# Seven normalizations: from quarters of four tiles scaled by one engine to quarters shared by two

## The chip, the cores and the metric

The kernel runs on one core of a Trainium2 chip. The core has five engines that run side by side, each through its own list of instructions: TensorE (PE) for matmuls and transposes, VectorE (DVE), ScalarE (ACT), GpSimd (POOL) and SyncE (SP), which issues DMAs. They wait for one another through semaphores. PSUM is the memory that PE writes its results to, in banks of 512 columns; SBUF is the main working memory. The metric is the device time of one execution in microseconds (us). Of the kernel before there are three timed runs: 1271.68, 1272.85 and 1272.95, with a median of 1272.85. A separate, profiled execution gave the trace that is read here.

## The reference

A stack of four transformer layers on an activation of 8 x 256 tokens x 128 channels. Each layer normalizes, then adds an attention and a mixture of experts, both fed by the normalized activation:

```python
xn = _layernorm(x, axis=-1)          # (x - mean) / sqrt(var + 1e-5), no weights
x = x + attention_l(xn) + experts_l(xn)
```

Layer 2 normalizes `xn` once more inside its attention, by its root mean square alone (`x * rsqrt(mean(x*x) + 1e-6) * g_ln`), and layer 3 has two more layer norms with weights inside its expert block, `(x - m) * rsqrt(v + eps) * w + b`. That makes seven normalizations in all, and everything behind each of them needs all of its result.

## The kernel before

The 2048 tokens lie in SBUF as 16 tiles (`TILES`) of 128 tokens x 128 channels, tokens on the partitions. The program is a list of 21 phases, one after the other. Every phase ends in `fence` (line 275): PE, DVE, ACT and POOL each drain, count `phase_end` up and wait until all four have. So no engine starts the next phase before the slowest has ended this one.

Seven phases are normalizations (numbered norm 1 to norm 7 here, in order). Norm 1 starts right after the setup, norm 4 is the one without a mean (`rms`), norms 6 and 7 have weights and biases, norm 4 a weight alone (`affine`). All have the same three parts:

* `norm_dve` (line 285) takes the statistics of the 16 tiles and forms the inverse root `rs` and the shift `ve` in a chain of small steps with one step on ACT (line 351). The last of these, line 319, counts `dve_out` up. Then DVE scales its eight tiles (line 326, in norm 4 line 324), one instruction per tile.
* `norm_act` (line 347) waits for line 319 and scales the other eight tiles (line 358, in norm 4 line 356).
* `norm_pe` (line 375) transposes all 16 tiles in order, with one transpose per tile (line 382). The 16 tiles are four quarters of four; quarter `q` goes into PSUM bank `q` of `ring`, and its last transpose counts `pe_out` up.

Which engine scales what goes by quarters: ACT has quarters 0 and 2, DVE has 1 and 3. PE waits ahead of each quarter for the last of its four tiles. Behind their scalings, ACT copies the transposed quarters 0 and 2 from PSUM to `xT` (lines 368 to 372) and DVE copies quarters 1 and 3 (`copy_T`, lines 341 to 345). These copies wait for `pe_out`. The order on every engine is that of the code; nothing is scheduled by a tool. `c` holds how often each semaphore has been counted up so far, so that each wait is for a constant.

What follows a normalization differs: norms 1, 2 and 7 are followed by the router of an expert block (`route_pe`, line 979), norm 3 by the choice of tokens in layer 2 (`top`, line 1620), norm 4 by the relative attention, norm 5 by a short folding of weights and then an attention, and norm 6 by an attention (its first matmuls are line 408).

Of the kernel before, what the change touches and what calls it, by code (L numbers as in the profile page):

```python
# [55 lines left out]
def build(nc, packs, x_in, out, sorted_in, sorted_out, stop=99):  # L56
    with ExitStack() as ctx:
# [3 lines left out]
        def sem(name):  # L61
            return ctx.enter_context(nc.semaphore(name))
# [66 lines left out]
        dve_out = sem("dve_out")  # L129
        act_out = sem("act_out")  # L130
# [154 lines left out]
        def norm_dve(dve, own, c, src, dst, rms, eps, affine):  # L285
            g = nc.vector
            for t in range(TILES):
                own.inc(g.bn_stats(stats[:, t, :], src[:, t, :]))
            own.wait(dve)
            for t in range(TILES):  # L290
                own.inc(g.bn_aggr(mv[:, t, :], stats[:, t, :]))
            own.wait(dve)
            if rms:
                own.inc(g.tensor_tensor(nt[:, :], mv[:, :, 0], mv[:, :, 0], ALU.mult))
                own.wait(dve)
                own.inc(g.tensor_tensor(nt[:, :], nt[:, :], mv[:, :, 1], ALU.add))
                own.wait(dve)
                g.tensor_scalar(ve[:, :], nt[:, :], eps, None, ALU.add).then_inc(dve_out, 1)
            else:
                g.tensor_scalar(ve[:, :], mv[:, :, 1], eps, None, ALU.add).then_inc(dve_out, 1)  # L300
            c["dve_out"] += 1
            dve.wait_ge(act_out, c["act_out"] + 1)
            c["act_out"] += 1
            own.inc(g.reciprocal(rs[:, :], sd[:, :]))
            own.wait(dve)

            own.inc(g.tensor_tensor(nt[:, :], ve[:, :], rs[:, :], ALU.mult))
            own.wait(dve)
            own.inc(g.tensor_tensor(nt[:, :], nt[:, :], rs[:, :], ALU.mult))
            own.wait(dve)  # L310
            own.inc(g.tensor_scalar(nt[:, :], nt[:, :], -0.5, 1.5, ALU.mult, ALU.add))
            own.wait(dve)
            own.inc(g.tensor_tensor(rs[:, :], rs[:, :], nt[:, :], ALU.mult))
            own.wait(dve)

            if not rms:
                own.inc(g.tensor_tensor(nt[:, :], mv[:, :, 0], rs[:, :], ALU.mult))
                own.wait(dve)
            g.tensor_scalar(ve[:, :], nt[:, :], -1.0, None, ALU.mult).then_inc(dve_out, 1)
            for t in range(TILES):  # L320
                if t // 4 % 2 == 0:
                    continue
                if rms:
                    ins = g.tensor_scalar(dst[:, t, :], src[:, t, :], rs[:, t:t + 1], None, ALU.mult)
                else:
                    ins = g.tensor_scalar(dst[:, t, :], src[:, t, :], mv[:, t, 0:1], rs[:, t:t + 1],
                                          ALU.subtract, ALU.mult)
                if t % 4 == 3:
                    ins.then_inc(dve_out, 1)
            c["dve_out"] += 3  # L330
            c["act_out"] += 2
            for q in (1, 3):
                dve.wait_ge(pe_out, c["pe_out"] + q + 1)
                copy_T(g, q, affine)
            c["pe_out"] += 4

        def copy_T(g, q, affine):

            dst = xT[:, 512 * q:512 * q + 512]
            if affine is None:  # L340
                g.tensor_copy(dst, ring[:, q, :])
            elif affine[1] is None:
                g.tensor_scalar(dst, ring[:, q, :], affine[0], None, ALU.mult)
            else:
                g.tensor_scalar(dst, ring[:, q, :], affine[0], affine[1], ALU.mult, ALU.add)

        def norm_act(act, c, src, dst, rms, affine):

            nc.scalar.activation(table_in[:, :], ones[:, 0:1], ACT.Sqrt)
            act.wait_ge(dve_out, c["dve_out"] + 1)  # L350
            nc.scalar.activation(sd[:, :], ve[:, :], ACT.Sqrt).then_inc(act_out, 1)
            act.wait_ge(dve_out, c["dve_out"] + 2)
            for t in range(TILES):
                if t // 4 % 2 == 0:
                    if rms:
                        ins = nc.scalar.activation(dst[:, t, :], src[:, t, :], ACT.Copy, scale=rs[:, t:t + 1])
                    else:
                        ins = nc.scalar.activation(dst[:, t, :], src[:, t, :], ACT.Identity, scale=rs[:, t:t + 1],  # L358
                                                   bias=ve[:, t:t + 1])
                    if t % 4 == 3:  # L360
                        ins.then_inc(act_out, 1)
            c["dve_out"] += 4
            c["act_out"] += 3
            for q in (0, 2):
                act.wait_ge(pe_out, c["pe_out"] + q + 1)
                dst = xT[:, 512 * q:512 * q + 512]
                if affine is None:
                    nc.scalar.activation(dst, ring[:, q, :], ACT.Copy)
                elif affine[1] is None:
                    nc.scalar.activation(dst, ring[:, q, :], ACT.Identity, scale=affine[0])  # L370
                else:
                    nc.scalar.activation(dst, ring[:, q, :], ACT.Identity, scale=affine[0], bias=affine[1])
            c["pe_out"] += 4

        def norm_pe(pe, c, dst):
            for t in range(TILES):
                q = t // 4
                if t % 4 == 0 and q % 2:
                    pe.wait_ge(dve_out, c["dve_out"] + 3 + q // 2)
                elif t % 4 == 0:  # L380
                    pe.wait_ge(act_out, c["act_out"] + 2 + q // 2)
                ins = nc.tensor.transpose(ring[:, q, (t % 4) * P:(t % 4 + 1) * P], dst[:, t, :], ident)  # L382
                if t % 4 == 3:
                    ins.then_inc(pe_out, 1)
            c["dve_out"] += 4
            c["act_out"] += 3
            c["pe_out"] += 4


# [1536 lines left out]
        def _(dve):  # L1926
            c = new_counts()
            own = Own(dve_done)
            for n, phase in enumerate(PHASES):
                arrivals(dve, phase, n)  # L1930
                if phase[0] == "setup":
                    for b in range(2):
                        own.inc(nc.vector.memset(Zb[b][:, 0, :, :, :], 0.0))
                        own.inc(nc.vector.memset(Zb[b][:, 1, :, :, :], 0.0))
                    own.wait(dve)
                    for b in range(2):
                        nc.vector.memset(Zb[b][:, 1, :, :, MAXROW:MAXROW + 2], -1.0)
                    nc.vector.memset(onesb[:, :], 1.0)

                    nc.vector.tensor_copy(identb[:, :], ident)  # L1940
                    flat = lambda v: v[:, :, :].rearrange("p a b -> p (a b)")
                    nc.vector.tensor_copy(flat(maskb), work[:, 0:2 * SEQ])
                    nc.vector.tensor_copy(flat(maskTb), work[:, 2 * SEQ:4 * SEQ])
                    nc.vector.tensor_scalar(before[:, :], work[:, 2 * SEQ:2 * SEQ + P], 0.0, None, ALU.is_equal)
                elif phase[0] == "norm":
                    norm_dve(dve, own, c, *phase[1:])
                elif phase[0] == "attention":
                    attention_dve(dve, own, phase[1])
                elif phase[0] == "route":
                    route_dve(dve, own, c, phase[1])  # L1950
                elif phase[0] == "sorted":
                    sorted_dve(dve, own, c, phase[1])
                elif phase[0] == "top":
                    top_dve(dve, own, c)
                elif phase[0] == "relative":
                    rel_dve(dve, own)
                elif phase[0] == "fold":
                    fold_dve(dve, c)
# [161 lines left out]
```

## Time and profile before

| | us |
|---|---|
| median of three runs | 1272.85 |
| lowest and highest run | 1271.68, 1272.95 |
| profiled execution, its own time | 1273.68 |
| span of its trace (first to last instruction) | 1271.9 |
| PE, DVE, ACT busy in the span | 942.9, 759.0, 604.4 |
| POOL busy in the span | 412.4 |

The span is 1.8 us shorter than the execution's own time. No engine is busy over the whole span: the program is a chain of phases, and in each another engine holds the others up. Norm 1 lasts 12.7 us from its first statistics (16.34) to the first matmul behind its fence (29.02), so seven of that length are about 7% of the time. The timeline shows merged rows: a row begins with its start and its duration in us, then the engine and the line, and ends with the number of instructions (x8). In square brackets stands how long the engine had been idle before, and what ended that. Rows of several instructions overlap by their pipeline, so that eight instructions of 0.48 us each can stand in one row of 3.19 us. PEld is the loading of the stationary operand on PE, which runs ahead of the matmul or transpose that uses it.

### The profile page before, as it was taken

How to read it: one execution, taken by the hardware profiler on the slowest of the kernel's cores; microseconds unless marked ns; L12 is line 12 of the kernel's file. 1: busy time of each engine (PE TensorE's matmuls, PEld its weight loads, DVE VectorE, ACT ScalarE, POOL GpSimd, SP SyncE). 2: the span in 40 equal slices, each digit the busy share in tenths (PEclk: the TensorE clock that was granted, in tenths of full speed). 3: DMA queues.
4: the chain of work that ended last, by engine and by line, in shares of the span. 5: the costliest groups of instructions: out<-in, count | busy, mean ns of one | idle time of the engine just before them, and what ended most of it. 6: DMA issues, size and time to landing. Idle time of an engine off the chain costs nothing. (4 is left out here: it accounts for less than half of the span.)

```text
span 1271.9 us, 25962 instructions
## 1 busy us (share of the span) xinstructions
PE 942.9 (74%) x9190; PEld 691.9 (54%) x9190; DVE 759.0 (60%) x1807; ACT 604.4 (48%) x989; POOL 412.4 (32%) x625
## 2 busy tenths in 40 slices
PE   2499997815999989602998689679996699963590
PEld 1456656714666659602677577546653466532490
DVE  4589973465767734225424544568995689953250
ACT  1168883412666743302024254438886488861130
POOL 1346511443566315570000000044440344402425
PEclk9989997955999989856559799869999799995695
DMA  9000002240000003213000000000000000000122
GB/s 359 16 14 15 10 2 58 75 157 1 23 22 13 17 18 89 68 52 155 0 1 1 0 0 0 1 1 2 2 3 1 1 2 2 3 1 13 57 58 69
DMA packets 39043, 43.84 MB, mean 34 GB/s; under 512 B 5152, under 2 KB 35616, under 8 KB 38432
## 3 DMA queue, kind: packets, MB, share of 16 engines
q1 hardware_dynamic: 21744, 28.14, 6.3%
q0 software_dynamic: 4096, 8.40, 2.1%
q10 hardware_dynamic: 13104, 5.97, 1.6%
q8 instruction: 64, 1.05, 0.3%
q14 instruction: 35, 0.29, 0.1%
HBM read 28.73 MB, written 13.76 MB: 33 GB/s over the span
## 5 line engine op out<-in xcount | busy, mean ns | idle before, releaser
L838 ACT ACTIVATE work<-ring 128x1024 f32<-128x1024 f32 (+1 forms) x256 | 249.1, 973 | 80.6 <-PE ring L580 50.1
L734 DVE TENSOR_REDUCE mrow<-ring 128x4 f32<-128x1024 f32 x192 | 233.5, 1219 | 34.4 <-PE ring L548 34.4
L454 POOL CAST Z<-work 128x512 bf16<-128x512 f32 (+1 forms) x120 | 80.5, 671 | 165.0 <-DVE work L429 91.3
L608 PE MATMUL bank<-work,Vaug 128*32 128x256 f32 (+1 forms) x2048 | 132.1, 371 | 1.9 <-DVE work L755 1.5
L382 PE MATMUL ring<-common,xn 128*128 128x128 f32 x64 | 14.2, 413 | 110.6 <-ACT xn L358 110.6
L530 PE MATMUL ring<-identb,Z 128*128 128x128 bf16 x1024 | 76.3, 235 | 17.7 <-DVE Z L451 17.4
L827 ACT ACTIVATE work<-bank 128x512 bf16<-128x512 bf16 x128 | 76.4, 597 | 15.0 <-PE bank L567 14.6
L530 PEld LDWEIGHTS ring<-identb,Z 128*128 128x128 bf16 x1024 | 66.2, 106 | 29.3 <-DVE Z L451 19.4
L608 PEld LDWEIGHTS bank<-work,Vaug 128*32 128x32 f32 x2048 | 64.2, 109 | 32.2 <-issue 3.6
L382 PEld LDWEIGHTS ring<-common,xn 128*128 128x128 f32 x64 | 12.9, 223 | 111.1 <-issue 111.1
L457 POOL MEMSET Z<- 128x64 bf16 x28 | 4.6, 166 | 179.5 <-PE bank L567 179.5
L1402 POOL DMA_INDIRECT xT<-sorted_out,place x48 | 47.2, 983 | 30.3 <-DMA sorted_out<-work 16.6
L548 PE MATMUL ring<-qkT 64*128 64x256 bf16 (+1 forms) x512 | 51.0, 285 | 6.4 <-DVE qkT L724 5.7
L567 PE MATMUL bank<-identb,Z 128*128 128x128 bf16 x512 | 51.9, 225 | 5.1 <-DVE Z L744 3.1
L1197 PE MATMUL bank<-common,work 128*128 128x128 f32 x91 | 27.2, 299 | 36.1 <-DMA work<-sorted_in 36.0
L580 PE MATMUL ring<-work,qkT 64*128 64x256 bf16 (+1 forms) x512 | 50.6, 278 | 2.8 <-DVE mrow L734 1.2
L1394 POOL COPY work<-region_b 128x768 f32 x39 | 32.2, 829 | 61.4 <-DVEq L278 34.7
L1377 POOL DMA_INDIRECT sorted_in<-xn,place x48 | 47.2, 984 | 12.9 <-issue 12.9
L820 ACT ACTIVATE qkT<-ring 128x1024 bf16<-128x1024 bf16 x32 | 32.8, 1024 | 38.1 <-PE ring L530 38.1
L731 DVE TENSOR_REDUCE mrow<-ring 128x2 f32<-128x256 f32 x64 | 27.1, 423 | 37.4 <-PE ring L555 37.3
L580 PE MATMUL ring<-work,shared 64*128 64x256 bf16 (+1 forms) x512 | 48.5, 268 | 0.0
L548 PE MATMUL ring<-shared 64*128 64x256 bf16 (+1 forms) x512 | 48.0, 266 | 0.6 <-ACT work L838 0.6
(314 smaller groups left out, 2209.4 us busy)
## 6 DMA issues: line engine op xcount, KB each, us to landing
work<-sorted_in SPq DMA_DIRECT2D x91, 64.0 KB, 1.8
sorted_out<-work ACTq DMA_DIRECT2D x91, 64.0 KB, 1.6
region_b<-in_pack SPq DMA_DIRECT2D x1, 4747.5 KB, 14.0
region_a<-in_pack SPq DMA_DIRECT2D x1, 4242.0 KB, 13.3
region_a<-in_pack SPq DMA_DIRECT2D x1, 3598.0 KB, 14.1
region_b<-in_pack SPq DMA_DIRECT2D x1, 3332.5 KB, 21.6
sorted_in<-z SPq DMA_DIRECT2D x2, 1024.0 KB, 17.6
out<-x SPq DMA_DIRECT2D x1, 1024.0 KB, 6.2
```

The costliest lines, as they stand in the source:

```text
L454: return g.tensor_copy(dst, src.unsqueeze(2).to_broadcast([P, R, count, HD]))
L530: ins = nc.tensor.transpose(ringb[:, s + p // 2, at:at + P], Zb[b % 2][:, w, t, 8 * h + 2 * p:8 * h + 2 * p + 2, :], identb[:, :])
L548: ins = nc.tensor.matmul(ring[:, s + h, at:at + keys], qkT[b % 2][head_rows(h), p, 0, t * P:(t + 1) * P], qkT[b % 2][head_rows(h), p, 1, 0 ...
L567: ins = nc.tensor.transpose(bank7b[:, at:at + P], Zb[b % 2][:, 0, t, 2 * p:2 * p + 2, :], identb[:, :])
L580: ins = nc.tensor.matmul(ring[:, s + h, t * SEQ:(t + 1) * SEQ - from_q], qkT[b % 2][head_rows(h), p, 1, t * P:(t + 1) * P], q2T[head_rows( ...
L608: ins = nc.tensor.matmul(bank6[32 * j:32 * j + 32, g * SEQ + from_q:(g + 1) * SEQ], Vaug[:, b % 2, t, 32 * head:32 * head + 32], PT[:, PT_ ...
L734: g.tensor_reduce(mrow[:, p, :], ring[:, s:s + 2, :].rearrange("p h (t n) -> p (h t) n", t=2), AX_X, ALU.max).then_inc(red_done, 1)
L820: g.activation(qkT[b % 2][:, 4 * h + 2:4 * h + 4, :, :], src, ACT.Copy).then_inc(tev_act, 1)
L827: g.activation(q2T[:, j % 2, :, :], bank7b[:, 0:512].rearrange("p (a n) -> p a n", a=2), ACT.Copy).then_inc(q2_evac, 1)
L838: g.activation(PT[:, PT_SLOT[p], :].rearrange("p (h n) -> p h n", h=2)[:, :, 0:width], ring[:, s:s + 2, 0:width], ACT.Exp, scale=SC).then_ ...
L1377: nc.gpsimd.indirect_dma_start(sorted_in, bass.IndirectOffsetOnAxis(place[:, t:t + 1], 0), source[:, t0, :], None).then_inc(scattered, 16)
L1402: nc.gpsimd.indirect_dma_start(back[:, t, :], None, sorted_out[0:J * P, :], bass.IndirectOffsetOnAxis(place[:, k * TILES + t:k * TILES + t ...
```

## The change

Every quarter is shared: DVE scales its tiles 0 and 1, ACT its tiles 2 and 3. Each engine still scales eight of the 16 tiles, with the same instructions. Each counts its semaphore up after each pair, four times instead of two. PE waits ahead of tile 0 of each quarter for DVE's pair and ahead of tile 2 for ACT's pair, so that there are eight waits per normalization in place of four. The copies out of PSUM, their order and their waits are as before; the counts in `c` follow the new numbers. New lines of code move what follows down: line 382 is line 386 in the changed kernel, line 326 stays, line 358 is line 362.

```diff
--- before.py
+++ after.py
@@ -318,21 +318,25 @@
                 own.wait(dve)
             g.tensor_scalar(ve[:, :], nt[:, :], -1.0, None, ALU.mult).then_inc(dve_out, 1)
             for t in range(TILES):
-                if t // 4 % 2 == 0:
+                if not on_dve(t):
                     continue
                 if rms:
                     ins = g.tensor_scalar(dst[:, t, :], src[:, t, :], rs[:, t:t + 1], None, ALU.mult)
                 else:
                     ins = g.tensor_scalar(dst[:, t, :], src[:, t, :], mv[:, t, 0:1], rs[:, t:t + 1],
                                           ALU.subtract, ALU.mult)
-                if t % 4 == 3:
+                if t % 4 == 1:
                     ins.then_inc(dve_out, 1)
-            c["dve_out"] += 3
-            c["act_out"] += 2
+            c["dve_out"] += 5
+            c["act_out"] += 4
             for q in (1, 3):
                 dve.wait_ge(pe_out, c["pe_out"] + q + 1)
                 copy_T(g, q, affine)
             c["pe_out"] += 4
+
+        def on_dve(t):
+
+            return t % 4 < 2
 
         def copy_T(g, q, affine):
 
@@ -351,7 +355,7 @@
             nc.scalar.activation(sd[:, :], ve[:, :], ACT.Sqrt).then_inc(act_out, 1)
             act.wait_ge(dve_out, c["dve_out"] + 2)
             for t in range(TILES):
-                if t // 4 % 2 == 0:
+                if not on_dve(t):
                     if rms:
                         ins = nc.scalar.activation(dst[:, t, :], src[:, t, :], ACT.Copy, scale=rs[:, t:t + 1])
                     else:
@@ -359,8 +363,8 @@
                                                    bias=ve[:, t:t + 1])
                     if t % 4 == 3:
                         ins.then_inc(act_out, 1)
-            c["dve_out"] += 4
-            c["act_out"] += 3
+            c["dve_out"] += 6
+            c["act_out"] += 5
             for q in (0, 2):
                 act.wait_ge(pe_out, c["pe_out"] + q + 1)
                 dst = xT[:, 512 * q:512 * q + 512]
@@ -375,15 +379,15 @@
         def norm_pe(pe, c, dst):
             for t in range(TILES):
                 q = t // 4
-                if t % 4 == 0 and q % 2:
-                    pe.wait_ge(dve_out, c["dve_out"] + 3 + q // 2)
-                elif t % 4 == 0:
-                    pe.wait_ge(act_out, c["act_out"] + 2 + q // 2)
+                if t % 4 == 0:
+                    pe.wait_ge(dve_out, c["dve_out"] + 3 + q)
+                if t % 4 == 2:
+                    pe.wait_ge(act_out, c["act_out"] + 2 + q)
                 ins = nc.tensor.transpose(ring[:, q, (t % 4) * P:(t % 4 + 1) * P], dst[:, t, :], ident)
                 if t % 4 == 3:
                     ins.then_inc(pe_out, 1)
-            c["dve_out"] += 4
-            c["act_out"] += 3
+            c["dve_out"] += 6
+            c["act_out"] += 5
             c["pe_out"] += 4
```

On DVE and ACT, the order of instructions reads alike in both kernels, eight scalings and then two copies; which tiles these are and which of them count is in the diff. PE's rows differ. Here is the first place, norm 1 on PE, ahead of the router's matmuls (`xn` is the normalized activation, `ring` the PSUM banks), before:

```order
L382 MATMUL ring<-common,xn 128x128 [waits loaded1,loaded0,act_out,phase_end]
L382 MATMUL ring<-common,xn 128x128 x3
L382 MATMUL ring<-common,xn 128x128 [waits dve_out]
L382 MATMUL ring<-common,xn 128x128 x3
L382 MATMUL ring<-common,xn 128x128 [waits act_out]
L382 MATMUL ring<-common,xn 128x128 x3
L382 MATMUL ring<-common,xn 128x128 [waits dve_out]
L382 MATMUL ring<-common,xn 128x128 x3
L979 MATMUL bank<-region_a,xT 128x14 [waits phase_end]
```

and the first half of it after the change:

```order
L386 MATMUL ring<-common,xn 128x128 [waits loaded1,loaded0,dve_out,phase_end]
L386 MATMUL ring<-common,xn 128x128
L386 MATMUL ring<-common,xn 128x128 [waits act_out]
L386 MATMUL ring<-common,xn 128x128
L386 MATMUL ring<-common,xn 128x128 [waits dve_out]
L386 MATMUL ring<-common,xn 128x128
L386 MATMUL ring<-common,xn 128x128 [waits act_out]
L386 MATMUL ring<-common,xn 128x128
L386 MATMUL ring<-common,xn 128x128 [waits dve_out]
```

Four waits, the first for `act_out`, have become eight, and the first now is for `dve_out`; ahead of each ACT pair PE waits a second time within the quarter. The second place is norm 4 on PE, where the scaled tiles lie in `work`, behind the loop of layer 2's experts (whose branch is the first row), before:

```order
L1666 COMPARE_AND_BRANCH
L382 MATMUL ring<-common,work 128x128 [waits act_out,phase_end]
L382 MATMUL ring<-common,work 128x128 x3
L382 MATMUL ring<-common,work 128x128 [waits dve_out]
L382 MATMUL ring<-common,work 128x128 x3
L382 MATMUL ring<-common,work 128x128 [waits act_out]
```

and after:

```order
L1670 COMPARE_AND_BRANCH
L386 MATMUL ring<-common,work 128x128 [waits dve_out,phase_end]
L386 MATMUL ring<-common,work 128x128
L386 MATMUL ring<-common,work 128x128 [waits act_out]
L386 MATMUL ring<-common,work 128x128
L386 MATMUL ring<-common,work 128x128 [waits dve_out]
L386 MATMUL ring<-common,work 128x128
L386 MATMUL ring<-common,work 128x128 [waits act_out]
```

Here too the first transposes moved from behind ACT's four tiles to behind DVE's two.

## Rows read from the trace of the kernel before

**Rows 1.** the page's head: the span of the trace

```profile
span 1271.9 us, 25962 instructions
```

**Rows 2.** the timeline of the first norm: start, duration, engine, line, operation, count [idle before]

```profile
22.64 2.14 DVE L326 TENSOR_SCALAR xn<-x,mv,rs 128x128 f32<-128x128 f32 x8
22.77 3.19 ACT L358 ACTIVATE xn<-x,ve,rs 128x128 f32<-128x128 f32 x8 [1.58 <-DVE ve L319]
24.53 3.27 PEld L382 LDWEIGHTS ring<-common,xn 128*128 128x128 f32 x16 [24.53 <-issue]
24.56 3.64 PE L382 MATMUL ring<-common,xn 128*128 128x128 f32 x16 [24.56 <-ACT xn L358]
25.86 0.57 ACT L368 ACTIVATE xT<-ring 128x512 f32<-128x512 f32 x1
28.24 0.69 DVE L341 COPY xT<-ring 128x512 f32<-128x512 f32 x1 [1.01 <-PE ring L382]
29.02 7.01 PE L979 MATMUL bank<-region_a,xT 128*128 128x14 f32 x32 [0.82 <-DVEq L278]
```

**Rows 3.** the same timeline cut after two and four tiles of ACT, and two of DVE

```profile
22.77 0.88 ACT L358 ACTIVATE xn<-x,ve,rs 128x128 f32<-128x128 f32 x2 [1.58 <-DVE ve L319]
...
22.77 1.65 ACT L358 ACTIVATE xn<-x,ve,rs 128x128 f32<-128x128 f32 x4 [1.58 <-DVE ve L319]
...
22.64 0.60 DVE L326 TENSOR_SCALAR xn<-x,mv,rs 128x128 f32<-128x128 f32 x2
```

**Rows 4.** DVE's and ACT's scalings and PE's transposes of xn: ns min/median/max, first and last start

```profile
L326 DVE TENSOR_SCALAR xn<-x,mv,rs x32: 336/340/344, 22.6 to 820.5; 128x128 f32<-128x128 f32 x32
...
L358 ACT ACTIVATE xn<-x,ve,rs x32: 477/479/495, 22.8 to 821.5; 128x128 f32<-128x128 f32 x32
...
L382 PE MATMUL ring<-common,xn x64: 272/421/447, 24.6 to 823.9; 128*128 128x128 f32 x64
```

**Rows 5.** the timeline of attention 3, where PE waits for a copy of DVE

```profile
992.17 0.69 DVE L426 COPY work<-bank 128x512 f32<-128x512 f32 x1 [1.32 <-PE bank L408]
992.92 0.51 PEld L408 LDWEIGHTS bank<-region_b,xT 128*128 128x128 f32 x3 [0.60 <-DVE work L426]
```

**Rows 6.** the timeline of the fourth norm, the one without subtraction; two lines cut after two tiles

```profile
719.36 0.47 DVE L324 TENSOR_SCALAR work<-xn,rs 128x128 f32<-128x128 f32 x2
...
719.48 0.69 ACT L356 ACTIVATE work<-xn,rs 128x128 f32<-128x128 f32 x2 [1.36 <-DVE ve L319]
...
719.48 2.44 ACT L356 ACTIVATE work<-xn,rs 128x128 f32<-128x128 f32 x8 [1.36 <-DVE ve L319]
720.90 3.65 PE L382 MATMUL ring<-common,work 128*128 128x128 f32 x16 [8.77 <-ACT work L356]
```

**Rows 7.** transposes of norms 1, 3, 4, 6, 7: busy PE, PEld, DVE, ACT, POOL; clock, DMA

```profile
24.56:28.20 3.64, 3.64 (x16) 3.24 (x16) 0.91 (x2) 2.47 (x6) 0.00 (x0) 1.00 1.00 332
584.11:587.41 3.30, 3.30 (x16) 3.07 (x16) 0.91 (x2) 2.35 (x6) 0.00 (x0) 0.57 0.98 426
720.90:724.55 3.65, 3.65 (x16) 3.24 (x16) 0.86 (x2) 2.40 (x6) 0.00 (x0) 0.50 0.00 0
986.52:990.00 3.48, 3.48 (x16) 3.24 (x16) 1.03 (x2) 2.71 (x6) 0.00 (x0) 0.54 0.00 0
1147.23:1150.57 3.34, 3.34 (x16) 3.11 (x16) 1.03 (x2) 2.58 (x6) 0.00 (x0) 0.57 0.00 0
```

**Rows 8.** busy time in PE's first stretch behind norms 1, 3, 4, 6 and 7

```profile
29.02:36.03 7.01, 7.01 (x32) 6.90 (x32) 0.00 (x0) 0.00 (x0) 0.00 (x0) 1.00 0.69 209
588.23:591.95 3.72, 3.72 (x16) 2.96 (x16) 0.00 (x0) 0.00 (x0) 0.74 (x2) 1.00 0.00 0
725.76:730.30 4.54, 4.54 (x11) 3.65 (x12) 0.42 (x1) 2.12 (x3) 0.28 (x1) 0.50 0.00 0
990.94:994.10 3.16, 2.71 (x12) 1.95 (x12) 0.70 (x2) 0.38 (x1) 1.02 (x3) 1.00 0.00 0
1151.51:1156.70 5.19, 5.17 (x32) 5.07 (x32) 0.00 (x0) 0.00 (x0) 0.00 (x0) 0.70 0.00 0
```

## The prediction

> **What bounds the kernel now.** I read the timeline of norm 1 first, because the change touches nothing but the seven normalizations, and each of them stands alone between two fences: what ends last inside it moves the whole rest of the program. The reader is to see a chain in [rows 2]. DVE begins to scale at 22.64 and ACT at 22.77. PE does nothing until ACT has scaled its four tiles of quarter 0, and transposes tile 0 at 24.56. From there PE runs without a gap: 16 transposes in 3.64 us. A transpose takes 0.42 us by itself [rows 4], so the pitch is (3.64 - 0.42) / 15 = 0.215 us, and the three later waits, all fulfilled long before, cost nothing. The transposes end at 28.20, DVE's copy of quarter 3 follows from 28.24 to 28.93, and the first matmul behind the fence starts at 29.02. So two things set the end: when PE may start, and PE's own 3.64 us. DVE is done with all eight scalings at 24.78 and ACT at 25.96, both well before PE needs the last ones.
>
> Next came the same view, cut short: two tiles of ACT take 0.88 us, four take 1.65, two of DVE 0.60 [rows 3]. The lines of the scalings say that this holds for the other norms too: 340 ns for DVE's and 479 for ACT's with little spread [rows 4]. Norm 4 is quicker on both engines [rows 6]. Last I looked at the clock in PE's stretches [rows 7, 8].
>
> **The change, part by part.**
>
> *The start of PE.* Tile 0 now waits for DVE's pair instead of ACT's four. The pair ends at 22.64 + 0.60 = 23.24. How long PE then takes to move, the trace shows elsewhere: DVE's copy ends at 992.17 + 0.69 = 992.86 and the weight load that waited for it starts at 992.92, 0.06 later [rows 5]; the transpose follows its load by 0.03 (24.53, 24.56 in [rows 2]). So tile 0 is transposed at 23.33 and not at 24.56: 1.23 earlier.
>
> *The new wait in the middle of quarter 0.* Queued behind it on PE are all 14 remaining transposes, and behind these DVE's last copy. ACT's pair ends at 22.77 + 0.88 = 23.65. ACT's release took from 22.77 + 1.65 = 24.42 to 24.56, so 0.14; tile 2 can go at 23.79. PE is ready for it at 23.33 + 2 x 0.215 = 23.76, so it waits 0.03. From there the margins grow, because PE needs 4 x 0.215 = 0.86 for a quarter and ACT only 2 x 0.39 = 0.78 for its pair (0.39 is (1.65 - 0.88) / 2). ACT's last tile is out at 25.96 + 0.14 = 26.10, and PE gets to tile 14 at 23.79 + 12 x 0.215 = 26.37. DVE's second pair is done at 22.64 + 3 x 0.26 + 0.34 = 23.76, and PE asks for it at 24.22. None of the other six waits holds PE. The last transpose ends at 23.79 + 13 x 0.215 + 0.42 = 27.00 in place of 28.20: 1.20 us earlier.
>
> *The end of the norm.* ACT still scales until 25.96 and then copies two quarters of 0.57 each [rows 2], both transposed by then or within half a microsecond: done by about 27.1. DVE's last copy runs from 27.04 to 27.73 and stays the last, so the 1.20 us reach the fence. The copies and their number are as before, and the additional counting of semaphores hangs on instructions that are there anyway; I take it at nothing, hidden under scalings that end 0.3 us and more before PE asks.
>
> *Norm 4.* DVE's pair ends at 719.36 + 0.47 = 719.83, so tile 0 goes at 719.92. ACT's pair ends at 719.48 + 0.69 = 720.17 and is seen at 720.31, before PE is ready at 720.35. PE starts at 719.92 in place of 720.90: 0.98 us. ACT's last tile (719.48 + 2.44 = 721.92) is no limit.
>
> *What I cannot read off.* A wait that blocks PE in the middle of a run does not occur in the norms of this trace. From below it costs nothing beyond the release, as the fulfilled waits show. From above it also lays open one weight load: 3.27 us for 16 that overlap [rows 2], a fifth of a microsecond each. With one wait per norm that really blocks, this is at most 7 x 0.2 = 1.4 us. I take 0.03, as the first wait of the norm shows its transpose 0.03 behind its load. The Trainium skill ("TensorE: Matmul & The Clock Gate", section "Architectural detail: the array is 16× 32×32, not 1× 128×128") says that PE can pull a weight load ahead of matmuls in flight; a wait between them would take that away, and by that rule I would add the 1.4 us. No row here shows such a wait between transposes.
>
> *Sum.* 6 x 1.20 + 0.98 = 8.18 us. The profiled execution took 1273.68 (span 1271.9 [rows 1] and 1.8 around it) and would take 1265.5. The median of the runs, 1272.85, lies 0.8 below it, so I forecast **1264.7**. Everything behind a norm waits at its fence and starts earlier by the same amount. The clock of PE is the one thing that need not simply shift.
>
> **The clock.** Each norm comes upon a PE that has stood idle for its statistics, at the lower level: 0.50, 1.2 GHz. (For norm 1 the profile writes 1.00, but its 16 transposes take 3.64 us, as in norm 4 at 0.50; I go by the duration.) In norms 3, 6 and 7 the clock rises to 2.4 GHz towards the end of the transposes, as the 3.30, 3.48 and 3.34 us and a granted mean above 0.50 show; in norms 1 and 4 it does not [rows 7]. (Norm 2, not shown, is like 6, and norm 5 like 4.) What then follows starts at the higher level in norms 3, 6 and 7, and at the lower in norms 1 and 4 [rows 8]. Whether the rise comes in the transposes or later is not tied to anything in the program that I can see, and the change alters when each burst starts. If all of these cases turned bad, line 1620 behind norm 3 would take up to 3.7 more, the matmuls behind norm 6 up to 2.7, the router behind norm 7 7.01 - 5.19 = 1.8, and the transposes themselves 0.34 + 0.16 + 0.30 = 0.8: 9.0 together. If the bad ones turned good, the router behind norm 1 could win the same 1.8 and the stretch behind norm 4 half of its 4.54, 2.3; with as much again behind norm 5 some 6. The burst keeps its length and its distance to the next stretch, so I take zero, and keep half of each as what may well happen: +4.5 and -3.
>
> **Rivals.**
>
> *The clock gives the gain back in part.* Half of the bad case: 1264.7 + 4.5 = 1269.2; the whole of it 1273.7, above the time before. For it speaks that three useful rises were had before, and nothing holds them in place. Against it, a redraw is as likely to win as to lose, and four executions of the kernel lie within 2 us. The Trainium skill (same page, "A second HAM failure mode: psum-queue depth-cycling") warns that small idle times between groups of matmuls keep the clock swinging. By that rule the eight waits would be to blame; by the sum above there is 0.03 us of such idling per norm, and in the trace of before none.
>
> *The clock wins.* Half of the good case: 1261.7.
>
> *Each added wait costs, fulfilled or not.* Then the change makes the kernel slower. The four added waits per norm are 28 in all, and the gain is gone when one costs 8.18 / 28 = 0.29 us. The dearest price that rows give is a PE that runs empty at each: a release of 0.14, a weight load laid open, 0.2, and the overlap of two transposes lost, 0.42 - 0.215 = 0.2. That is 28 x 0.54 = 15.1, and 1264.7 + 15.1 = 1279.8. Against it stands the pitch of 0.215 across three waits in every norm.
>
> *PE gets going only with ACT's pair.* Something holds tile 0 until 23.79: the gain is 24.56 - 23.79 = 0.77 in six norms and 720.90 - 720.31 = 0.59 in norm 4, 5.2 in all, and the time 1267.6. No row speaks for it, since DVE starts ahead of ACT and is quicker.
>
> **The numbers.** The likeliest case, with its own range of 1262.5 to 1267, 0.64; clock gives back 0.15, a third of it beyond 1270.3; clock wins 0.13; PE held for ACT 0.05; waits cost 0.03. A measurement of this kernel can tell 0.2%, 2.5 us, from no change, so faster means below 1270.3 and slower above 1275.4. Faster: 0.64 + 0.10 + 0.13 + 0.05 = 0.92; same 0.06; slower 0.02. The range of 1259.5 to 1270 takes in half the clock's good and bad case and leaves out some 0.12.
>
> **What would show it.** In each norm, the time from DVE's first scaling to the first transpose should fall from 1.92 us (22.64 to 24.56) to about 0.7, and in norm 4 from 1.54 to 0.56; the 16 transposes should still take 3.3 to 3.7 us; DVE's copy should be last, 0.04 behind them; from the first scaling to the first instruction behind the fence it should be 1.2 us less. A third transpose that comes more than 0.5 us behind the first, or ACT's copies ending after DVE's, would show a step wrong. If the norms shorten as said and the total does not, the granted clock in the stretches behind norms 1, 3, 4, 6 and 7 is where to look. The forecast falls if the transposes take 4 us or more, or if those stretches together grow by 4 us.

## Result: 36 us less, of which the normalizations are a fifth

| | before | after |
|---|---|---|
| median of the runs, us | 1272.9 | 1236.6 |
| lowest and highest | 1271.68, 1273.95 | 1235.42, 1237.94 |
| profiled execution's own time | 1273.68 | 1235.42 |
| span of its trace | 1271.9 | 1233.6 |

The ratio is 0.9715, with a 95% interval of 0.9699 to 0.9732. The forecast of 1264.7 with a range of 1259.5 to 1270 missed it: the direction was right, the gain more than four times too small.

**The norms did what they should.** The timeline of norm 1 after the change, which answers to [rows 2] (start, duration, engine, line, operation, count; idle time before it in brackets):

```profile
22.41 2.14 DVE L326 TENSOR_SCALAR xn<-x,mv,rs 128x128 f32<-128x128 f32 x8
22.54 3.19 ACT L362 ACTIVATE xn<-x,ve,rs 128x128 f32<-128x128 f32 x8 [1.58 <-DVE ve L319]
23.12 3.19 PEld L386 LDWEIGHTS ring<-common,xn 128*128 128x128 f32 x16 [23.12 <-issue]
23.15 3.40 PE L386 MATMUL ring<-common,xn 128*128 128x128 f32 x16 [23.15 <-DVE xn L326]
25.13 0.69 DVE L345 COPY xT<-ring 128x512 f32<-128x512 f32 x1 [0.58 <-PE ring L386]
25.63 1.05 ACT L372 ACTIVATE xT<-ring 128x512 f32<-128x512 f32 x2
26.59 0.69 DVE L345 COPY xT<-ring 128x512 f32<-128x512 f32 x1 [0.77 <-PE ring L386]
...
27.37 5.03 PE L983 MATMUL bank<-region_a,xT 128*128 128x14 f32 x32 [0.82 <-DVEq L278]
```

The first transpose comes 0.74 us behind DVE's first scaling (22.41, 23.15) instead of 1.92. What ended PE's wait is now DVE's `xn`, no longer ACT's. PE runs without a gap again, ACT's two copies are over at 26.68, DVE's last copy ends last at 27.28, and the fence follows. The busy times of the transposes of norms 1, 3, 4 and 7, which answer to [rows 7] (busy us and count of PE, PEld, DVE, ACT, POOL, then granted clock and DMA):

```profile
23.15:26.55 3.40, 3.40 (x16) 3.12 (x16) 2.09 (x7) 3.40 (x9) 0.00 (x0) 1.00 0.89 348
...
578.37:582.02 3.65, 3.65 (x16) 3.19 (x16) 2.09 (x7) 3.53 (x9) 0.00 (x0) 0.50 1.13 489
688.76:692.15 3.39, 3.39 (x16) 3.16 (x16) 1.78 (x7) 3.08 (x9) 0.00 (x0) 0.56 0.00 0
...
1111.19:1114.84 3.65, 3.64 (x16) 3.19 (x16) 2.20 (x7) 3.65 (x9) 0.00 (x0) 0.50 0.00 0
```

Sixteen transposes at a clock of 0.50 still take 3.65 us, with eight waits among them in place of four; where the clock rose towards the end, 3.39 and 3.40. From DVE's first scaling to the first instruction behind the fence, read in the timelines in the same way, each norm takes:

| norm | 1 | 2 | 3 | 4 | 5 | 6 | 7 | sum |
|---|---|---|---|---|---|---|---|---|
| before | 6.38 | 6.33 | 6.03 | 6.07 | 6.38 | 6.32 | 6.20 | 43.7 |
| after | 4.96 | 5.24 | 5.20 | 4.89 | 5.20 | 5.32 | 5.33 | 36.1 |

That is 7.6 us less, against 8.2 forecast. Norm 5, with the clock at 0.50 in both, gives 1.18, where 1.20 was forecast; the smallest gains are in norms 3 and 7, whose transposes had the end of their run at the higher clock before (3.30 and 3.34 in [rows 7]) and do not have it now.

**Where the other 29 us went.** The page's rows of PE's busy share and of the granted clock have 40 equal slices (9 is 90% or more). Before:

```profile
PE   2499997815999989602998689679996699963590
...
PEclk9989997955999989856559799869999799995695
```

and after:

```profile
PE   2499997824999989902698698589996699963590
...
PEclk9589998955999998955799899779998799995795
```

In slices 20 and 21 of before, 604 to 668 us, PE is at 9 and its clock at 5: busy all the time, and at 1.2 GHz. No two slices after are like that. The stretch lies in the phase behind norm 3, in which layer 2 chooses its tokens, and most of it is PE's selection loop: eight turns, each of four matmuls of 512 columns (line 1636, in the changed kernel 1640) and 16 of a single column (line 1641, now 1645). Before, PE's timeline shows two turns like this:

```profile
605.25 3.75 PE L1636 MATMUL ring<-work,xg 128*128 128x512 f32 x4 [2.37 <-issue]
608.80 3.41 PE L1641 MATMUL ring<-common,work 128*128 128x1 f32 x16
612.07 3.76 PE L1636 MATMUL ring<-work,xg 128*128 128x512 f32 x4
615.63 3.41 PE L1641 MATMUL ring<-common,work 128*128 128x1 f32 x16
```

and after:

```profile
599.85 3.52 PE L1640 MATMUL ring<-work,xg 128*128 128x512 f32 x4 [2.37 <-issue]
603.21 1.84 PE L1645 MATMUL ring<-common,work 128*128 128x1 f32 x16
604.92 1.96 PE L1640 MATMUL ring<-work,xg 128*128 128x512 f32 x4
606.72 1.84 PE L1645 MATMUL ring<-common,work 128*128 128x1 f32 x16
```

From turn to turn PE is not idle in either: it is the limit of this loop, and its turn is 612.07 - 605.25 = 6.82 us before. After, the first turn takes 5.07 and the next 604.92 to 608.42, 3.50. The clock's columns tell why. The whole loop before, and six us of it (same columns as in the windows above):

```profile
605.25:660.35 55.10, 54.75 (x160) 38.14 (x161) 20.93 (x30) 6.17 (x16) 4.45 (x8) 0.50 0.00 0
...
610.00:616.00 6.00, 6.00 (x18) 3.93 (x17) 2.76 (x4) 0.21 (x2) 0.40 (x1) 0.50 0.00 0
```

and its first two after:

```profile
600.00:606.00 6.00, 6.00 (x23) 3.64 (x24) 4.49 (x8) 0.77 (x2) 0.40 (x1) 0.75 0.00 0
606.00:612.00 6.00, 6.00 (x40) 4.57 (x38) 4.72 (x8) 1.37 (x3) 0.40 (x1) 1.00 0.00 0
```

In the kernel before the loop was at 1.2 GHz from its first turn to its last. In the changed kernel the clock rose to 2.4 GHz within the first turn and stayed. From the loop's first matmul to the first of the next stage it is 660.35 - 605.25 = 55.10 us before and 629.93 - 599.85 = 30.08 after: **25.0 us** of the 38.3 by which the span fell, in one place of which no line was changed. Of the rest, 7.6 lie in the norms, 0.2 in the setup, and the remaining 5.5 in other stretches behind norms. PE's first stretch behind norms 1, 3, 4, 6 and 7, to be held against [rows 8]:

```profile
27.37:32.40 5.03, 5.03 (x32) 4.92 (x32) 0.00 (x0) 0.00 (x0) 0.00 (x0) 0.72 1.14 346
582.83:586.55 3.72, 3.72 (x16) 2.95 (x16) 0.00 (x0) 0.00 (x0) 0.74 (x2) 1.00 0.31 133
693.33:697.60 4.27, 4.27 (x20) 3.76 (x21) 1.54 (x3) 2.18 (x4) 0.32 (x1) 1.00 0.00 2
954.51:958.60 4.09, 4.09 (x12) 3.15 (x12) 0.69 (x1) 0.38 (x1) 1.01 (x3) 0.57 0.00 0
1115.77:1120.40 4.63, 4.60 (x32) 4.50 (x32) 0.00 (x0) 0.00 (x0) 0.00 (x0) 0.79 0.00 0
```

The router behind norm 1 got the higher clock for part of its way, 5.03 in place of 7.01. The phase behind norm 4 begins at 1.00 (from norm 4's to norm 5's statistics it is 3.45 us less, of which the norm is 1.18). Behind norm 6 it is the other way: 0.57 in place of 1.00, and from norm 6 to norm 7 the kernel is 0.6 us longer although norm 6 is 1.0 shorter.

### The profile page after: what moved, and what is told of

Read it like the earlier page. It is cut to its first block and busy times, and to the rows that moved or that the text cites. A ratio compares the mean times of both kernels' runs of the same rounds, so it can differ in the third digit from the quotient of the medians.

```text
span 1233.6 us, 25962 instructions
## 1 busy us (share of the span) xinstructions
PE 914.4 (74%) x9190; PEld 670.9 (54%) x9190; DVE 758.8 (62%) x1807; ACT 603.5 (49%) x989; POOL 409.6 (33%) x625
```

## The experiments

**Theory A.** Whether the selection loop comes to the higher clock is decided in its first turn, by when the loop begins; the change moved that moment. Each later turn repeats the first, so that a loop that has missed it stays at 1.2 GHz. **Rivals:** B, the shared norms leave the engines in another state and that frees the loop, so that a mere delay is only a delay; C, the six other norms are needed for it, or do it alone; D, something else than the clock makes the turns long.

**A delay alone: d1, d2, d5.** The small steps stand in DVE's chain, ahead of the step for which PE's transposes before the loop wait. `nt` is not used there.

```diff
+            for _ in range(10):            # d1; 8 in d2, 4 in d5
+                step(g.tensor_scalar(nt[:, :], nt[:, :], 1.0, None, ALU.mult))
             g.tensor_scalar(slot, cum, -1.0, None, ALU.add).then_inc(dve_out, 1)
```

d1, ten steps in the kernel before:

> The kernel before, with ten extra small DVE steps (some 0.21 us each, 2.1 us in all) ahead of the step that lets PE start towards layer 2's selection loop (lines 1636 and 1641 of the kernel before); nothing else is changed. Theory A (the loop's clock depends on when the loop begins): the loop begins 2.1 us later, which may be enough to bring the clock to 2.4 GHz in its first turn; the eight turns then take 3.5 us in place of 6.83, some 25 us less, and the kernel gets faster by adding work: 1272.9 + 2.1 - 25 = 1250. Rival B (the normalizations themselves free the loop, by how the engines stand when it begins): a delay is only a delay, 1272.9 + 2.1 = 1275.

It took 1249.34 (1246.57 to 1250.69) beside 1272.89 of the kernel before in the same job, a ratio of 0.981 [0.979, 0.984]. Work was added and the kernel became faster by 23.6 us. PE's timeline of d1 from the loop's beginning:

```profile
605.43 3.62 PE L1644 MATMUL ring<-work,xg 128*128 128x512 f32 x4 [2.37 <-issue]
608.89 1.84 PE L1649 MATMUL ring<-common,work 128*128 128x1 f32 x16
610.59 1.96 PE L1644 MATMUL ring<-work,xg 128*128 128x512 f32 x4
```

The wide matmuls of the first turn still take 3.62 us, those of the second 1.96, as after the change. B is out.

d2, eight steps in the changed kernel:

> The changed kernel, with eight such DVE steps (1.7 us) at the same place. Theory A: the loop begins at a moment at which its first turn no longer brings the clock up, all eight turns run at 1.2 GHz, and the gain is gone: 1236.6 + 1.7 + 25 = 1263. Rival B: 1236.6 + 1.7 = 1238.

Three of its four executions took 1262.9 to 1265.5, the fourth 1237.05. Against the 1236.6 of the changed kernel, a delay of 1.7 us cost 26 to 29 us in three cases and next to nothing in one. The line of the wide matmuls in the profiled one of the three (ns, minimum, median, maximum, first and last start):

```profile
L1644 PE MATMUL ring<-work,xg x32: 1061/1061/1201, 603.6 to 654.0; 128*128 128x512 f32 x32
```

A median of 1061 ns, as at 1.2 GHz, where the changed kernel without delay has 592.

d5, four steps in the kernel before:

> The kernel before with four small DVE steps more (0.8 us) ahead of the selection loop, where ten (2.1 us) brought it to the higher clock. Theory A: 0.8 us is not enough, the loop stays at 1.2 GHz: 1272.9 + 0.8 = 1273.7. Rival E (what the ten steps did was to change the state of PE or its queue at the loop, and four do the same): about 1249.

1274.45 (1270.09 to 1275.2) beside 1270.19, ratio 1.002 [0.999, 1.004], with 1061 ns in the same line. So it is not the steps themselves: four of them leave the loop slow in all four executions, ten make it fast in all four. (The place on a trace's own axis says nothing by itself: the loop begins at 605.43 in d1 and at 605.25 in the kernel before, with other results. The stretches ahead of it differ between executions by their clock: the matmuls of line 1620, 3.72 us in the kernel before, took 5.63 in d1's trace and 6.04 in d5's. So the loop there moved by more than the added steps.)

**Norm 3 alone, and all but norm 3: d3, d4.** `NEW` holds the places, in the list of phases, of the norms that are shared; the functions of the norm take the old or the new form by it.

```diff
+        NEW = (9,)                         # d3: norm 3; d4: (1, 5, 11, 13, 16, 18)
-                    norm_dve(dve, own, c, *phase[1:])
+                    norm_dve(dve, own, c, *phase[1:], n in NEW)
...
-            return t % 4 < 2
+            return t % 4 < 2 if new else t // 4 % 2 == 1
```

> The kernel before with the change in norm 3 alone, the one right ahead of the selection loop. Theory A: this one norm moves the loop by its 1.2 us and that is enough: 1272.9 - 1.2 - 25 = 1247. Rival C (the seven shifts are needed together, or the loop's clock has to do with the norms further ahead): 1272.9 - 1.2 = 1271.7.

Three executions took 1269.41 to 1270.77, one 1246.11. The expectation of 1247 was met once in four: norm 3 alone can bring the loop to the higher clock, but mostly it did not. In the profiled execution, one of the three, the loop's wide matmuls are slow:

```profile
L1644 PE MATMUL ring<-work,xg x32: 1061/1061/1201, 603.2 to 653.7; 128*128 128x512 f32 x32
```

> The changed kernel with norm 3 as before and the other six changed. Theory A: the loop begins where it began in the kernel before, with respect to what the clock sees, and runs at 1.2 GHz: 1236.6 + 1.2 + 25 = 1263. Rival C: the six others keep the loop at the higher clock, 1236.6 + 1.2 = 1238.

1260.86 to 1261.62 in three executions and 1255.87 in the fourth; with 1061 ns in the loop, as A expected, and 11.8 us less than the kernel before by the medians (ratio 0.990 [0.987, 0.993]). So the six other norms did not free the loop by themselves, and with a slow loop they and the stretches behind them are worth some 12 us. With norm 3 the seven free it mostly, without it they did not, and norm 3 alone is not always enough: part of C holds.

**The loop's beginning against the clock's last fall.** The traces show what the beginning has to be held against. Windows cut where the clock fell ahead of the loop, and where the loop begins; before:

```profile
588.23:597.17 8.94, 3.72 (x16) 2.96 (x16) 2.85 (x10) 1.88 (x3) 0.74 (x2) 1.00 0.00 1
597.17:605.25 8.08, 1.11 (x4) 0.74 (x5) 5.53 (x15) 0.60 (x1) 0.00 (x0) 0.50 0.00 0
```

and after:

```profile
582.83:589.37 6.54, 3.72 (x16) 2.95 (x16) 0.90 (x2) 1.63 (x2) 0.74 (x2) 1.00 0.18 77
589.37:599.85 10.48, 1.11 (x4) 0.74 (x5) 7.47 (x21) 0.85 (x3) 0.00 (x0) 0.50 0.00 0
```

The loop begins 8.08 us behind the fall before and 10.48 after. Read in the same way it is 8.48 in d3, 7.99 in d4, 12.25 in d2 and 12.04 in d5, all with the slow loop, and 10.29 in d1 and 10.57 in the changed kernel's second trace (after_again, below), both with the fast one. The eight traces without added matmuls fall into place by it, one trace of each kernel and two of the changed one: fast at 10.3 to 10.6, slow on either side. That is an order found in traces; no run set this distance on purpose.

**The clock brought up on purpose: w1, w2, w4, w5.** PE gets matmuls to do, whose results nobody reads, while it waits for DVE's choice, and a few between the small transposes and the loop.

```diff
             ins.then_inc(pe_out, 1)
+            for _ in range(18):            # w1, w2; 9 in w4, w5, w6
+                mm(ring[:, 4, :], ident, x[:, 0:4, :].rearrange("p t c -> p (t c)"), start=True, stop=True)
             pe.wait_ge(dve_out, c["dve_out"] + 2)
...
                 ins = nc.tensor.transpose(bank7[:, (2 + t) * P:(3 + t) * P], pr[:, t * P:(t + 1) * P], ident)
             ins.then_inc(pe_out, 1)
+            for _ in range(4):             # 2 in w4, w5, w6
+                mm(ring[:, 4, :], ident, x[:, 0:4, :].rearrange("p t c -> p (t c)"), start=True, stop=True)
```

In the kernel before, 18 and 4:

> The kernel before, with 18 matmuls of 512 columns more on PE while it waits for DVE's choice of tokens, and four more between the small transposes and the selection loop; their results are not used. Theory A (the clock at the start of the selection loop decides): the loop finds PE at 2.4 GHz, eight turns take 8 x 3.5 = 28 in place of 54.6 us, and the kernel takes 1272.9 - 26.6 = 1246, in every execution. Rival D (the loop cannot hold the higher clock, or something else than the clock makes its turns long in the kernel before): 1273 or a little more.

1250.83 (1246.18 to 1251.81), ratio 0.983 [0.980, 0.986]. In the changed kernel:

> The changed kernel with the same additional matmuls. Theory A: the loop, which came to the higher clock in its first turn by itself, now has it from the start: 5.1 - 3.5 = 1.6 us less in that turn, 1236.6 - 1.6 = 1235, and no execution falls back to 1263. Then the difference to the kernel before with the same matmuls is what the change is worth by itself: 1246 - 1235 = 11, of which 8.2 were forecast. Rival D: 1237 or more.

1236.41 (1236.31 to 1237.15), as without them. The loop is at 2.4 GHz from its first turn in both (592 ns at the minimum and the median), so D is out: the loop's instructions are the same, and only the clock that they meet differs. That the times stay above the forecast is my own slip. PE's timeline of w2:

```profile
589.27 15.61 PE L1632 MATMUL ring<-x,common 128*128 128x512 f32 x36
604.72 0.27 PE L1635 MATMUL bank<-common,work 128*128 128x128 f32 x1
```

The 18 matmuls take 15.61 us, 0.86 each and twice what I had reckoned (a matmul on `f32` data shows two records here), and hold up the small transposes: these begin 604.72 - 585.71 = 19.0 us behind the start of line 1620 (here 1628), in the changed kernel 596.37 - 582.83 = 13.5, so some 5.5 later. With half as many:

> The kernel before with 9 and 2 additional matmuls in place of 18 and 4: a matmul of this kind took 0.86 us at 2.4 GHz in the runs with 18 and 4, twice what was reckoned, and so these outlasted the wait that they were to fill by some 4.5 us. Theory A: the loop at 2.4 GHz from its first turn and no delay of its beginning: 1272.9 - 26.6 = 1246. If the shorter filling lets the clock fall ahead of the loop, 1249 to 1273, by the turn in which it rises.

1244.26 (1242.61 to 1244.84), ratio 0.977 [0.975, 0.980].

> The changed kernel with 9 and 2 additional matmuls. Theory A: the delay of 4.5 us in the run with 18 and 4 goes, 1236.4 - 4.5 - 1 = 1231; the difference to the kernel before with the same matmuls is the change with the loop's clock taken out of it, 8 from the norms and up to 6 from the stretches behind them.

1234.1 (1230.75 to 1235.96), ratio 0.970 [0.968, 0.973], 3 us above what I had expected and 2.5 below the changed kernel by the medians. In w5 the additional matmuls end ahead of the wait's end, and the loop is at full speed at once:

```profile
584.15 7.89 PE L1632 MATMUL ring<-x,common 128*128 128x512 f32 x18
...
597.15 1.96 PE L1648 MATMUL ring<-work,xg 128*128 128x512 f32 x4 [0.65 <-issue]
598.95 1.84 PE L1653 MATMUL ring<-common,work 128*128 128x1 f32 x16
600.65 1.96 PE L1648 MATMUL ring<-work,xg 128*128 128x512 f32 x4
```

Between w4 and w5 stands the change with the loop's clock taken out of it: 1244.26 - 1234.1 = 10.2 us. The norms are about 7.6 of it, by the table above; the rest lies in stretches behind them, whose clock is not the same in the two: line 1620 alone took 5.82 us in w4's trace and 3.72 in w5's.

**The same for the norms: w3, w6.** Eight (w3) or four (w6) such matmuls at the start of `norm_pe`, beside those of w2 and w5.

```diff
         def norm_pe(pe, c, dst, new):
+            for _ in range(8):             # 4 in w6
+                nc.tensor.matmul(ring[:, 4, :], ident, x[:, 0:4, :].rearrange("p t c -> p (t c)"), start=True, stop=True)
```

> The changed kernel with those matmuls, and eight of the same kind at the start of each norm, while PE waits for the statistics. If the clock at the end of the norms is what the stretches behind them hang on, then all seven transposes run at 2.4 GHz (bounded by ACT's scalings, some 0.5 us less each), the router behind norms 1 and 7 and the stretches behind norms 4 and 5 begin at it: some 3.5 + 2 + 2 + 1.5 us less, 1235 - 12 = 1223. If the additional matmuls themselves delay the first transpose, or the clock is lost in the router's narrow matmuls, little or nothing of that: 1232 to 1236.

1233.4 (1232.2 to 1234.39). With eight, the first transpose had to wait for them, as the slip above has it.

> The changed kernel with 9 and 2 additional matmuls at the selection loop and 4 in place of 8 at the start of each norm, which held up the first transpose by about 1 us when they were 8. Expected: 1231, less 7 x 0.5 for transposes at 2.4 GHz that are held by ACT's scalings alone, less 2 to 5 in the stretches behind the norms: 1223 to 1226. If the clock falls again before it is of use, 1231.

1228.97 (1227.58 to 1234.56), ratio 0.967 [0.965, 0.970] to the kernel before: the fastest version of these, by 7.6 us over the changed kernel's 1236.6 by medians, where 11 to 14 had been expected. Its norm 1 shows what then limits a norm:

```profile
22.52 3.19 ACT L362 ACTIVATE xn<-x,ve,rs 128x128 f32<-128x128 f32 x8 [1.58 <-DVE ve L319]
...
23.05 3.15 PE L392 MATMUL ring<-common,xn 128*128 128x128 f32 x16 [1.21 <-DVE xn L326]
...
25.61 1.06 ACT L372 ACTIVATE xT<-ring 128x512 f32<-128x512 f32 x2
25.75 0.20 PEld L392 LDWEIGHTS ring<-common,xn 128*128 128x128 f32 x2 [0.35 <-ACT xn L362]
26.23 0.69 DVE L345 COPY xT<-ring 128x512 f32<-128x512 f32 x1 [0.85 <-PE ring L392]
```

PE now waits for ACT's pairs, and the end is ACT's eight scalings (22.52 to 25.71), then the last two transposes and DVE's copy. In norm 4 of the same trace the sixteen transposes still take 3.30 us, at a mean clock of 0.58. The clock was up while the four matmuls ran, but these ended at 679.72, PE then was idle for 3.37 us, and the clock fell at 682.46, ahead of the first transpose at 683.09.

**Once more: after_again.** No edit.

> The changed kernel once more, to see whether its selection loop comes to the higher clock in every execution. Theory A, with the loop's beginning tied to the clock by the stretches ahead of it: 1235 to 1238 in all. If that is chance from execution to execution, some of the executions near 1262.

Five executions took 1233.46 to 1238.76, one 1259.26. With the four of the first comparison, nine of ten executions of the changed kernel had the fast loop by their times; of the 29 executions of the kernel before in these comparisons none was below 1268.96.

## Why the prediction was wrong

*The start of PE* was right: 0.74 us from the first scaling to the first transpose in norm 1, where 0.7 was forecast. The weight load came 0.11 behind DVE's pair (22.41 + 0.60 = 23.01, 23.12) and not 0.06, if the pair took the 0.60 of [rows 3].

*The new wait in the quarter* costs next to nothing. The first three transposes, with the wait ahead of the third, take 0.87 us in norm 1 and in norm 2, and two pitches of 0.215 and one transpose of 0.42 are 0.85:

```profile
23.15 0.87 PE L386 MATMUL ring<-common,xn 128*128 128x128 f32 x3 [23.15 <-DVE xn L326]
```

The upper bound of 1.4 us, and with it what I had drawn from the Trainium skill ("TensorE: Matmul & The Clock Gate", section "Architectural detail: the array is 16× 32×32, not 1× 128×128") on weight loads pulled ahead, was not reached.

*The end of the norm* was right; DVE's copy stays last, 0.6 to 0.8 us behind ACT's in the seven norms. *The sum of the norms* was 8.18 and measured 7.6. That the two are so close is in part luck: norms 2, 3, 6 and 7 lost the late rise of their clock and gave 0.83 to 1.09 each, norms 1 and 4 got one and gave 1.42 and 1.18, where 1.20 and 0.98 were forecast.

*The step that failed is the clock*, "I take zero, and keep half of each as what may well happen: +4.5 and -3". Its mechanism was named, that a rise of the clock does not shift with the program and that what follows begins at another level, but its size was taken from the wrong stretch. Behind each norm I priced only PE's first stretch, behind norm 3 line 1620 with 3.72 us. Line 1620 was at the higher clock before and after. The loop that comes 13 us later, 55 us of PE at 0.50 by the page's row of the clock, stood in no row that I had chosen, and so the good case was "some 6" where it was 29 by the medians. In the two traces it is 30.5: 25.0 in the loop and 0.8 beside it behind norm 3, 2.4 behind norm 1 (2.0 of them in the router), 2.3 behind norm 4 and 2.6 behind norm 7, less 1.6 behind norm 6 and about half a us each behind norms 2 and 5. What made the 2.6 behind norm 7 is open but for 0.6 in its router. The rival that the clock wins was right in kind; with 1261.7 its time was 25 us off.

The rivals of costly waits and of a PE held for ACT are out by the timeline above. The Trainium skill's warning of a clock kept swinging by small idle times ("TensorE: Matmul & The Clock Gate", "A second HAM failure mode: psum-queue depth-cycling") finds nothing here to hold on to: between the transposes there is no idle time to speak of, and five of the seven norms take the 3.65 us at 0.50 that norm 4 took before.

**What stays open.** The loop misses the rise or has it by when it begins, and in the eight traces above by how far behind the clock's last fall that is. The Trainium skill ("TensorE: Matmul & The Clock Gate", Part 1, section "What's actually happening") says that a monitor sets the clock by PE's activity, and that it runs free, not reset by a kernel's start; by that rule one kernel should meet it differently from execution to execution. Rows agree in part: d2 and d3 fell both ways, and the changed kernel did once in ten. But the kernel before missed it 29 times of 29, and d1 and d5 gave the same each time. Something ties the loop's beginning to the clock's changes in most executions. That stretches of PE ahead of it, which run shorter by what they get of the higher clock, pull the program into step with it is my guess; no experiment here tests it. Nor was d4's one execution of 1255.87 traced, so that its loop is not known to have been slow.

## What to carry to other kernels

A small shift of time ahead of a stretch that is limited by TensorE can be worth many times itself, up or down, if the stretch repeats itself without a pause and hangs between the two levels of the clock: look through the whole program for long stretches at 0.50 with PE fully busy, not only at what lies next to the edit. Such a stretch should be brought to the higher clock on purpose, with idle matmuls in the wait ahead of it, which made the kernel before 28 us faster without this change (1244.26 to 1272.14); by their times all sixteen executions of w1, w2, w4 and w5 had the fast loop. Without that, a change of 8 us in the norms shows as one of 36.

## What was not expected of the hardware

A stretch in which PE was busy for 54.75 of 55.10 us stayed at 1.2 GHz throughout, eight turns of 6.82 us each. The same instructions held 2.4 GHz to the end of the loop, at 3.50 us a turn, once the clock had risen in the first turn. Both are steady, and some 2 us more or less between the clock's last fall and the loop go with the one or the other (10.3 to 10.6 fast, 8.0 to 8.5 and 12.0 to 12.3 slow): with 25 us at stake, in a kernel whose executions otherwise agree within some 7 us (1268.96 to 1276.22 for the kernel before).
